# Reassociating K^T V: the V projection is replaced by a grouped product of ln^T and k

## The diff under test

V is no longer computed. For groups of 4 to 6 tiles (`STARTS`) TensorE first makes k of all tiles of the group, then 16 units (2 halves of k by 8 chunks of channels) of ln^T k, each a run of 4 to 6 matmuls of 512 columns accumulated in one PSUM bank. VectorE adds each unit's bank to a fp32 sum in SBUF (`gt`); for the last group it writes bf16 instead. The V weights then multiply that sum once (`kv_unit`, 64 matmuls of 128 columns). GpSimd sums k over the tiles (`k_accumulate`), and 8 small matmuls against ones bring that sum to where 8 transposes can lay it out. TensorE transposes ln of 4 tiles in place of 8. `kv_unit` yields the block diagonal already transposed, so the transposes of `kvbd` go. At the boundary the q products of the first tiles are put between the units of the last group, and V weights, Q weights, projection weights, biases and the tiles of x are loaded at other times. In stage 2 the q product comes after the projection of a tile rather than ahead of it, one tile earlier.

```diff
@@ sizes and buffers @@
-HEAD = 8
 FIRST = 4
-PET = HEAD
+STARTS = (0, 4, 10, 16, 22, 27, NT)
+NG = len(STARTS) - 1
+LNS = 9
...
+    gt = sbt("gt", [128, 16 * 512], F32)
+    xa = sbt("xa", [128, 4 * D], F32)
+    ring = sbt("ring", [128, 17 * D], BF16)
+    kacc = sbt("kacc", [128, D], F32)
+    ksr = sbt("ksr", [128, D], BF16)
...
+    units = [("k", 0, n) for n in range(FIRST)] + [("k", 1, 0), ("k", 1, 1)]
+    banks = [0, 1, 2, 3, 4, 5]
...
+    for g in range(1, NG):
+        units += [("k", h, n) for n in range(STARTS[g], STARTS[g + 1]) for h in range(2)]
+        banks += [(4 + i) % 6 for i in range(len(banks), len(units))]
+        units += [("g", g, h, c) for h in range(2) for c in range(8)]
+        banks += [2 + i % 4 if g == NG - 1 else (4 + i) % 6 for i in range(len(banks), len(units))]
@@ tensor_program @@
-        def kv_acc(n):
-            e.wait_ge(kex, count("k", group_no[("k", 1, n)]))
-            e.wait_ge(vcp, count("v", group_no[("v", 1, n)]))
+        def g_unit(g, h, c):
+            i = unit_no[("g", g, h, c)]
+            bank_free(e, i)
+            first, end = STARTS[g], STARTS[g + 1]
+            for n in range(first, end):
+                if c == 0:
+                    e.wait_ge(kex, k_count(h, n))
+                m = e.matmul(bank[banks[i]], lns(n)[:, 128 * c:128 * (c + 1)],
+                             kts(n)[:, 512 * h:512 * (h + 1)],
+                             start=(n == first), stop=(n == end - 1))
+            m.then_inc(gmm, 1)
...
+        def kv_unit(h, cs):
+            if 0 in cs:
+                e.wait_ge(wv_s[h], 16)
+                e.wait_ge(qsq, 3 + h)
+            for c in cs:
+                e.wait_ge(gev, g_count(NG - 1, h, c))
+                for j in range(4):
+                    m = e.matmul(mm[h][:, 128 * j:128 * (j + 1)],
+                                 w_half(wa, c, h)[:, 128 * j:128 * (j + 1)],
+                                 gtb(8 * h + c)[:, 128 * j:128 * (j + 1)],
+                                 start=(c == 0 and j == 0), stop=(c == 7 and j == 3),
+                                 skip_group_check=True)
...
+        for g in range(1, NG):
+            for n in range(STARTS[g], STARTS[g + 1]):
+                e.wait_ge(ltr[n % 4], ln_moved(n))
+                k_unit(0, n)
+                k_unit(1, n)
+            if g < NG - 1:
+                for h in range(2):
+                    for c in range(8):
+                        g_unit(g, h, c)
+
+
+        last = NG - 1
         for i in range(4):
             e.wait_ge(wq_s[i], 16)
...
         for c in range(8):
+            g_unit(last, 0, c)
+            if c == 1:
+                q_half(0)
+            if c == 3:
+                q_half(1)
+            if c == 5:
+                k_sum()
+            if c == 7:
+                k_sum_rows()
+                q_half(2)
+        for c in range(8):
+            g_unit(last, 1, c)
+            if c == 1:
+                q_half(3)
+            if c == 5:
+                kv_unit(0, range(8))
+        kv_unit(1, range(8))
         for c in range(0, 8, 2):
             merge(c)
             merge(c + 1)
             q_half(4 + c // 2)
...
         for n in range(NT - 2):
-            if 0 < n < NT - 3:
-                q_half(2 * n + 6)
-                q_half(2 * n + 7)
             proj(n, 0)
             proj(n, 1)
+            if n + 4 < NT:
+                q_half(2 * n + 8)
+                q_half(2 * n + 9)
@@ vector_program @@
-        def v_evict(h, n):
...
+        def g_evict(g, h, c):
...
+            e.wait_ge(gmm, g_count(g, h, c))
+            if g == 0:
+                e.tensor_copy(gts(u), p).then_inc(gev, 1)
+            elif g < NG - 1:
+                e.tensor_tensor(gts(u), p, gts(u), ALU.add).then_inc(gev, 1)
+            else:
+                if u in (1, 3, 5, 9):
+                    e.drain()
+                e.tensor_tensor(gtb(u), p, gts(u), ALU.add).then_inc(gev, 1)
...
+            for n in range(s + 3, end):
+                ln_step(n)
+                if 1 < g < NG - 1 and n == s + 3:
+                    quant_w(2 * g - 2)
...
+        for c in range(8):
+            g_evict(last, 0, c)
+        e.wait_ge(kst, 1)
+        e.memset(kvT, 0.0)
+        for c in range(8):
+            g_evict(last, 1, c)
+            if c == 1:
+                normaliser(0)
+            if c == 4:
+                normaliser(1)
+            if c == 5:
+                e.drain()
+                kv_evict(0)
+        kv_evict(1)
@@ gpsimd_program @@
+        def k_accumulate(n):
+            e.wait_ge(kex, k_count(1, n))
+            if n == 0:
+                e.tensor_copy(kacc[:], kts(0)).then_inc(kac, 1)
+            else:
+                e.wait_ge(kac, n)
+                e.tensor_tensor(ksr[:] if n == NT - 1 else kacc[:], kacc[:], kts(n), ALU.add).then_inc(kac, 1)
```

More of the change, by code:

```diff
@@ L95, in build_nc @@
     iot = sem("iot")
-    xld = [sem("xld%d" % i) for i in range(8)]
-    xlp = [sem("xlp%d" % i) for i in range(1, HEAD)]
+    xld = [sem("xld%d" % i) for i in range(4)]
+    xlp = [sem("xlp%d" % i) for i in range(1, FIRST)]
+    x2l = [sem("x2l%d" % i) for i in range(8)]
     wk_s = [sem("wk%d_s" % i) for i in range(4)]
@@ L148, in blk, with chunks, x2_loaded, lnt @@
         return ap.rearrange("p (b k) -> p b k", k=32)
+    def chunks(ap):
+        return ap.rearrange("p (c i) -> p c i", c=8)
     def xs1(n):
-        return xr[:, (n % 4) * D:(n % 4 + 1) * D]
+        return xa[:, (n % 4) * D:(n % 4 + 1) * D]
     def xs2(n):
-        return xr[:, (n % 8) * D:(n % 8 + 1) * D]
+        return gt[:, ((n + 4) % 8) * D:((n + 4) % 8 + 1) * D]
     def x1_loaded(n):
[L158 to L162, removed]
+        return 16 * sum(not 1 <= m < FIRST for m in range(n % 4, n + 1, 4))
+    def x2_loaded(n):
+        return 16 * (n // 8 + 1)
     def lns(n):
-        return ln_tm[:, (n % 4) * D:(n % 4 + 1) * D]
-    def xdT(n):
[L168 to L181, removed]
+        return slot(n % LNS)
+    def lnt(n):
+        return lnT[:, n * D:(n + 1) * D]
+    def lnT_tile(c, n):
+        return lnT[:, n * D + c * 128:n * D + (c + 1) * 128]
+    def ln_moved(n):
+        return 16 * (n // 4 - FIRST // 4 + 1)
+    def group_of(n):
+        return sum(s <= n for s in STARTS) - 1
+    def kts(n):
+        return slot(LNS + n - STARTS[group_of(n)])
+    def gts(u):
+        return gt[:, 512 * u:512 * (u + 1)]
+    def gtb(u):
+        return y8[:].bitcast(BF16) if u == 0 else gt[:].bitcast(BF16)[:, 512 * (u - 1):512 * u]
+    def l2w(j):
+        return wq[:].bitcast(F32)[:, (j % 2) * D:(j % 2 + 1) * D]
+    def xdw(j):
+        return wq[:, (4 + j % 2) * D:(5 + j % 2) * D]
+    def qtm(n):
+        return slot(5 + n % 4)
+    def qT(n):
+        return slot((14, 15, 16, 9)[n % 4])
+    def xdT(n):
+        return slot(10 + n % 3)
     def l2s(n):
-        return l2[:, (n % 2) * D:(n % 2 + 1) * D]
+        return xa[:, (n % 2) * D:(n % 2 + 1) * D]
     def xds(n):
-        return xdb[:, (n % 2) * D:(n % 2 + 1) * D]
+        return xa[:].bitcast(BF16)[:, (4 + n % 2) * D:(5 + n % 2) * D]
     def bns(n, h):
@@ L231, in w_half, with wa_chunk, k_count, g_count @@
         return w[:, 4096 * h + 512 * c:4096 * h + 512 * (c + 1)]
[L234 to L239, removed]
-    def count(kind, i):
[L242 to L258, removed]
+    def wa_chunk(c):
+        return wa[:].rearrange("p (h c k) -> p h c k", h=2, k=512)[:, :, c, :]
+    units = [("k", 0, n) for n in range(FIRST)] + [("k", 1, 0), ("k", 1, 1)]
+    banks = [0, 1, 2, 3, 4, 5]
+    units += [("g", 0, 0, c) for c in range(8)] + [("k", 1, 2), ("k", 1, 3)]
+    banks += [0, 1, 2, 3, 0, 1, 2, 3, 0, 1]
+    units += [("g", 0, 1, c) for c in range(8)]
+    banks += [2, 3, 4, 5, 0, 1, 2, 3]
+    for g in range(1, NG):
[3 more added lines that the diff above has]
+        banks += [2 + i % 4 if g == NG - 1 else (4 + i) % 6 for i in range(len(banks), len(units))]
+    unit_no = {u: i for i, u in enumerate(units)}
+    def count(kind, i):
+        return sum(u[0] == kind for u in units[:i + 1])
+    def k_count(h, n):
+        return count("k", unit_no[("k", h, n)])
+    def g_count(g, h, c):
+        return count("g", unit_no[("g", g, h, c)])
+    def bank_free(e, i):
+        for j in range(i - 1, -1, -1):
+            if banks[j] == banks[i]:
+                e.wait_ge(ksq if units[j][0] == "k" else gev, count(units[j][0], j))
+                break
+    MCV = (1, 3, 5, 7)
     def merged(e, c):
@@ L267, in merge_bank, with load1, load2, wf_load @@
         return att[:] if c % 2 == 0 else ffp[:]
[L269 to L274, removed]
-    def sync_program(e):
-        def load(n, dst, s):
-            e.dma_start(out=dst, in_=x_d[128 * n:128 * (n + 1), :]).then_inc(xld[s], 16)
+    def sync_program(e):
+        def load1(n):
+            e.dma_start(out=xs1(n), in_=x_d[128 * n:128 * (n + 1), :]).then_inc(xld[n % 4], 16)
+        def load2(n):
```

(167 more changed lines are left out.)

370 lines of the change are left out of this document (139 added, 231 removed).

## The program it belongs to

```python
x = x + attn(_layernorm(x), W_qkv, W_proj, b_proj)
x = x + ffn(_layernorm(x), weight, bias)

def attn(x, W_qkv, W_proj, b_proj):          # 16 heads of 64 channels
    q, k, v = x @ W_qkv.T                    # split into heads
    q = jnp.exp(-0.5 * jnp.square(q))
    k = jnp.exp(-0.5 * jnp.square(k))
    kv = jnp.einsum('bhnd,bhne->bhde', k, v)     # sum over all 4,096 tokens
    k_sum = k.sum(axis=2)
    z = 1.0 / (jnp.einsum('bhnd,bhd->bhn', q, k_sum) + 1e-06)
    out = jnp.einsum('bhnd,bhde,bhn->bhne', q, kv, z)
    return out @ W_proj.T + b_proj

def ffn(x, weight, bias):
    # both operands are rounded to a 6-bit grid with one scale per block of 32, then multiplied
    ...
    return xd @ wd.T + bias
```

## Where the time went without the edit

| | before |
|---|---|
| device time, median of 3 runs | 619.29 us (618.12 to 620.57) |
| span of the profiled execution, slowest core | 616.1 us (the 8 cores 611.5 to 616.1) |
| time of the profiled execution's core by engine: PE (matmul) busy | 585.8 us, 95% |
| DVE (VectorE) busy | 452.5 us, 73% |
| ACT (ScalarE) busy | 292.6 us, 47% |
| POOL (GpSimd) busy | 228.1 us, 37% |
| chain that ended last, PE share | 81% |
| matmuls | 2,928 |

### Profiler output for the unedited kernel

How to read it: one execution, slowest core, us unless ns; L and a number is a source line. 1 busy time by engine, 2 the same in 40 slices (tenths; PEclk the granted TensorE clock), 3 DMA queues, 4 the chain that set the end, 5 groups by cost and what they waited for, 6 DMA issues and landing times.

```text
span 616.1 us, 9642 instructions; the slowest of 8 cores (611.5 to 616.1 us)
## 1 busy us (share of the span) xinstructions
PE 585.8 (95%) x2928; PEld 271.8 (44%) x2928; DVE 452.5 (73%) x637; ACT 292.6 (47%) x561; POOL 228.1 (37%) x125
## 2 busy tenths in 40 slices
PE   1999999999999999997899999999999999999887
PEld 1444554444444444443344444444444444444333
DVE  5254455765765775366988898989988898989876
ACT  2572033333333334374746465655556464646452
POOL 3100000000000000029566665747475756566563
PEclk9999999999999999999999999999999999999999
DMA  8992618889789656136244545555754645454434
GB/s 189 238 176 81 137 22 190 153 185 194 151 200 201 163 117 157 48 87 171 45 127 138 162 147 138 171 136 171 137 171 126 180 123 171 135 157 138 103 84 171
DMA packets 116737, 89.22 MB, mean 145 GB/s; under 512 B 101200, under 2 KB 101200, under 8 KB 116432
## 3 DMA queue, kind: packets, MB, share of 16 engines
q1 hardware_dynamic: 113664, 76.56, 46.7%
q0 software_dynamic: 3024, 12.06, 11.5%
HBM read 55.57 MB, written 16.78 MB: 117 GB/s over the span
## 4 chain that ended last, share of the span: by engine, by line
PE 81%; DVE 7%; DMA 5%; DVEq 3%; issue 2%; POOL 1%; ACT 0%; SPq 0%; ACTq 0%; POOLq 0%
PE mm L373 18%; PE att L373 18%; PE mm L396 14%; PE att L417 14%; PE ffp L432 13%; DMA wk_sb<-wk 2%; PE ffp L382 2%; DMA wv_sb<-wv_sb 2%; DVE y L603 1%; DVE tr L597 1%; DMA ln_tm<-xdb 1%; DVEq L598 1%; DVE tr L687 1%; DVE vt L683 1%; DVEq L682 1%
## 5 line engine op out<-in xcount | busy, mean ns | idle before, releaser
L926 POOL TENSOR_TENSOR wv_sb<-wv_sb,zr 128x1024 bf16<-128x1024 bf16 x32 | 60.8, 1901 | 191.7 <-DVE zr L691 191.7
L417 PE MATMUL att<-wk_sb,wv_sb 128*128 128x512 bf16 x512 | 115.7, 379 | 5.0 <-DMA wv_sb<-wv_sb 3.4
L396 PE MATMUL mm<-wq_sb,lnT 128*128 128x512 bf16 x512 | 116.2, 379 | 0.0
L432 PE MATMUL ffp<-wd_sb,ln_tm 128*128 128x512 bf16 x464 | 106.5, 383 | 5.4 <-DMA ln_tm<-xdb 4.7
L373 PE MATMUL mm<-wk_sb,lnT 128*128 128x512 bf16 x448 | 103.8, 383 | 1.3 <-DMA wk_sb<-wk 0.7
L373 PE MATMUL att<-wv_sb,lnT 128*128 128x512 bf16 x448 | 101.5, 379 | 0.0
L589 DVE CAST vt<-att 128x512 bf16<-128x512 f32 x56 | 38.6, 689 | 70.8 <-PE att L373 70.8
L417 PEld LDWEIGHTS att<-wk_sb,wv_sb 128*128 128x128 bf16 x512 | 49.9, 98 | 66.1 <-issue 6.4
L922 POOL TENSOR_TENSOR xr<-xr,kt 128x1024 f32<-128x1024 f32 x32 | 75.5, 2360 | 3.7 <-ACT l L808 3.7
L396 PEld LDWEIGHTS mm<-wq_sb,lnT 128*128 128x128 bf16 x512 | 50.0, 98 | 59.9
L918 POOL TENSOR_TENSOR xr<-xr,kt 128x1024 f32<-128x1024 f32 x32 | 75.5, 2360 | 0.0
(11 more groups left out here) (96 smaller groups left out, 662.9 us busy)
## 6 DMA issues: line engine op xcount, KB each, us to landing
xr<-x SPq DMA_DIRECT2D x57, 512.0 KB, 4.6
out<-xr SPq DMA_DIRECT2D x31, 512.0 KB, 2.9
l<-wf SPq DMA_DIRECT2D x8, 512.0 KB, 6.1
xr<-x POOLq DMA_DIRECT2D x7, 512.0 KB, 12.1
wk_sb<-wk POOLq DMA_DIRECT2D x4, 512.0 KB, 14.6
wv_sb<-wv POOLq DMA_DIRECT2D x2, 1024.0 KB, 22.6
wq_sb<-wq POOLq DMA_DIRECT2D x4, 512.0 KB, 8.7
xr<-wp POOLq DMA_DIRECT2D x4, 512.0 KB, 8.0
```

Of the source, the lines that this page charges most:

```text
L396: m = e.matmul(mm[h], lnT_tile(c, n), w_cols(wq, c, 512 * h), start=(c == 0), stop=(c == 7))
L417: m = e.matmul(mm[2 + g], qT(n)[:, 128 * c:128 * (c + 1)], w_half(wk, c, g), start=(c == 0), stop=(c == 7))
L432: m = e.matmul(kvp[g], xdT(n)[:, 128 * c:128 * (c + 1)], w_cols(wd, c, 512 * g), start=(c == 0), stop=(c == 7))
L926: e.tensor_tensor(heads(qtm(n)), heads(qtm(n)), zs(n).broadcast_to([128, 16, 64]), ALU.mult).then_inc(qzd, 1)
```

## Measured

The kernel now needs 2.1% more time.

The changed kernel takes 635.83 us (median of 4 runs, 631.11 to 643.52) beside 619.26 us before (618.12 to 620.57): 1.0211 times as long, 95% interval 1.0144 to 1.0277. It is slower by about 13 us where 14 us faster was forecast. The ratio goes by its three runs of 631.11 to 638.99 us, as the fourth lies more than 1.5% above the fastest. The profiled execution of the changed kernel is that fourth one, so its core 6, which ended after 616.0 us, is read beside its slowest core 3 (642.0 us).

What follows compares the result with a forecast made beforehand. Stage 1 was taken as bound by TensorE, busy 179.4 of 180 us. Sum: 619.3 - 13.0 - 3 + 1.5 + 1 + 1 = 606.8 us; with allowances partly pessimistic, 605 us was taken, range 600 to 612.

Steps and rivals of the forecast that it cites:

- Net 13.0 us off TensorE.: Stage 1, TensorE: accumulation of k^T v (14.9 us) and transposes (2.3 us) go, new small matmuls (4.2 us) come.
- Evictions keep up; 1.5 us for waits at group changes and at the start.: Stage 1: VectorE's evictions keep pace with 1.3 us TensorE units, even with norm steps between; 1.5 us allowed for waits.
- GpSimd's sum of k stays off the path.: Stage 1: GpSimd's summing of k over the tiles was claimed to stay off the path; no time was allowed.
- The boundary.: Between stages: q and its normaliser start inside the last group, so 3 us of TensorE's idle time come back.
- VectorE's queue: At the boundary: evictions with two normalisers between them may hold the V-weight product about 1 us.
- The tail.: End of stage 2: up to 1 us lost, as q runs out one tile sooner.
- The prediction's rival: Boundary loads or VectorE's bursts at group changes starve TensorE 4 us in each of five groups: about 626 us; slower 0.05.

## Looking back

### Why the prediction was wrong

**The main cause.** The changed kernel is slower because the transposes of ln reach TensorE late in the bursts of K products. Before, each tile gave TensorE four units (two of K, two of V, 6.9 us), and VectorE, which made the norms, had to be only as fast. Now TensorE takes a tile in 3.45 us within a burst, and chores for the FFN weights stand in the way in two queues. In VectorE's, the norms of the burst's last three tiles have two quantisations between and behind them. In SyncE's, the transpose of the first quantised block and the load of the next stand ahead of the last tile's transpose. With the quantisation moved behind the three norms, and its transpose and that load behind the last tile's transpose, all waits in the middle groups (tiles 10 to 26; 10 to 13 us on every core) were gone and the ratio to the kernel before went from 1.0211 to 0.9959, about 16 us. The waits make up most of that; what the rest is made of (slower matmuls behind them, the last group) was not separated.

No run moved the work of one queue alone, so the share of each is read from traces, not shown by a change. On the slowest core of the changed kernel the first wait of each middle group (4.22, 1.33 and 1.50 us) is for a norm that came late from VectorE. The second, which two of them have (2.06 and 3.64 us), is for a transpose that SyncE issued 1.7 and 1.1 us after its norm was ready, and that took 6.2 and 6.4 us to land beside the weights' transpose, where one alone takes 3.1 us.

**"Net 13.0 us off TensorE."** It was forecast that leaving out the accumulation of k^T v and some transposes, less the small new products, saves 13.0 us. This held. TensorE's busy time is 585.8 us before and 572.8 us on the core of the changed kernel that waited least (a few matmuls can be missing from either, so that the two agree to the decimal is luck). With quantisations and loads both moved, the core that waited least ended after 598.5 us, 13.0 us before the fastest core of the kernel before (611.5 us). That is near the whole sum of the forecast, 12.5 us, in which this term is the largest.

**"Evictions keep up; 1.5 us for waits at group changes and at the start."** The first half held: an eviction takes 0.68 us (0.61 was estimated), and TensorE does not wait for it. The second half is the step that failed: waits at group changes were put at 1.5 us. It weighed VectorE's load in the stretch of ln^T k only, and not in the K burst behind it, where TensorE needs tiles twice as fast and the quantisations stand in the queue; SyncE's queue it did not weigh at all. In place of 1.5 us the slowest core waited 38.9 us for transposes and core 6 about 17 us. VectorE's busy share of 112.9 of 180 us had hidden it: the order within a burst decides, and not the average.

**"GpSimd's sum of k stays off the path."** Wrong as well, by a way that no wait shows. GpSimd was never waited for, but its adds stretched VectorE's norm from 0.81 to 1.15 us in the mean (2.69 in one case) and the product of the quantisation from 1.23 to 2.70 us. With the sum of k made of 16 columns only, these lengths fell back and the waits in the middle groups fell from about 11 to 3 us. What was left were the waits for the last tile of a burst, held in SyncE's queue. The time went from 1.0211 to 1.0156 of the kernel before, a step within the two intervals, for the last group kept its waits. The two causes overlap: they remove the same waits, so 16 us and this are not to be added. The Trainium skill (GPSIMD Engine Reference, 1. Specifications) says that GpSimd shares its SBUF interfaces with VectorE, with contention for instructions in a two-port mode or with two SBUF inputs; the trace agrees: the one-input reduction stayed at 1.22 us and the evictions, which read one operand from PSUM, at 0.68 us. Here it was the later of the two that waited: a product with two SBUF inputs that began 0.13 us ahead of an add kept its 1.23 us, and the add took 3.08 us.

**The boundary.** 3 us were expected back, less 1 us for VectorE's queue, and the core that waited least has 0.9 us of idle time in the 32 us there where 5.3 us were before. So this term held on TensorE, and more. But it was bought by moving the loads of Q and projection weights into the last group's K burst, and that price was not in the sum. Beside those loads a transpose of ln landed after 12.3 us in the median; with the loads held back until the transposes had landed, after 3.1 us. The cost differs by core and run, 4 to 26 us, and the kernel's time is that of the unluckiest of 8 cores: with the sum of k narrowed, cores of one run ended between 602.1 and 630.2 us. Moving both loads later turned it into a wait for the Q weights of 7.0 to 11.3 us; moving only the projection weights took the ratio from 1.0211 to 1.0147, within the two intervals; loads of Q weights earlier, those of the projection weights later and quantisations moved together gave 614.81 us, 1.2% under the kernel before. The Trainium skill (DMA: Bandwidth & Descriptors, Queues, rings and completion order) says that each DMA engine goes round between queues with work, a packet at a time. That the transposes are late beside loads issued from another queue fits this, but the runs don't show the packets' order.

**The tail.** Up to 1 us was forecast. From 580 us to the end TensorE idles 8.9 of 36.0 us on core 6, before 8.5 of 36.1 us: about 0.5 us.

**The clock adds to the longer waits.** Within the waits of 11.9 and 14.2 us the granted clock fell to the lower of its two levels (0.50 in the records, 1.2 GHz). A run of sixteen matmuls right behind a wait of 3.64 us took 5.30 us where it takes 3.61 us at 2.4 GHz; behind the waits of 1.33 and 2.06 us it took 3.61 us. Over the last group's K burst the slowest core was granted 0.74 in the mean.

**The other side.** The prediction's rival (boundary loads and VectorE's bursts starve TensorE by 4 us in each of five groups, 626 us) was near the right mechanism, without SyncE's queue, and being slower was given a chance of 0.05. The rows at hand allowed more: K bursts run at twice the former pace, and two quantisations (about 4.5 us each) plus three norm steps (about 2.4 us each) are some 16 us of the 20.7 us of a burst of six tiles.

**What stays open.** How much of the 16 us is VectorE's order and how much SyncE's is open. With the quantisations and the loads both moved, 4.0 to 6.8 us of wait are left in the last group on seven of eight cores. That they come from the Q weights still in flight is likely, since the wait is for the group's first tile, whose transpose is issued 2 to 9 us behind three of the four loads, and since holding these back removed such waits; but no run took out that load with all else in place.

### What to carry to other kernels

When work is grouped, look at the pace within each burst and at every engine's order in it, and not at busy shares: an off-path engine with 37% free time can still deliver the next input late, and moving one background task behind the urgent ones, in the engine's queue and in the one that issues its transfers, may be worth more than the algebra. Count what GpSimd runs beside VectorE as a price on VectorE's instructions. And place large weight loads where no short, urgent transpose shares the DMA engines with them, for on 8 cores the unluckiest one sets the time.

### What the runs showed of the hardware

- GpSimd adds of 1,024 columns (2.1 us each) lengthened a VectorE norm up to 2.69 us (0.81 alone), a product with two SBUF inputs up to 3.10 us (1.23 alone) and a step over 32 columns up to 1.90 us (0.18 alone); a reduction and adds with one PSUM operand kept their length. Where the product had begun first, it kept its length and the add took 3.08 us:

```profile
142.53 1.23 DVE L670 TENSOR_TENSOR y<-wq_sb,small 128x1024 fp8e4<-128x1024 f32 x1
142.66 3.08 POOL L962 TENSOR_TENSOR kacc<-kacc,ring 128x1024 f32<-128x1024 f32 x1 [22.04 <-ACT ring L844]
```

- A DMA transpose of one tile landed after 3.1 us alone and 12.3 us in the median beside weight loads, and up to 36.2 us. On the slowest core of the changed kernel the issues of four transposes of the last group alone held SyncE's queue for 36.29 us (start us, us):

```profile
215.43 36.29 SPq L306 DMA_TRANSPOSE lnT<-ring  x4
```

- DMA engines were busy all through that stretch but moved little: from 236 to 240 us 83 GB/s and from 256 to 260 us 64 GB/s, with TensorE's granted clock at its lower level.

```profile
236.00:240.00 4.00, 0.00 (x0) 0.00 (x0) 0.00 (x0) 0.00 (x0) 0.00 (x0) 0.50 1.74 83
...
256.00:260.00 4.00, 0.00 (x0) 0.00 (x0) 0.00 (x0) 0.00 (x0) 0.00 (x0) 0.50 1.43 64
```
